# A residual formed when a chunk is normalised, and loaded as the first value of the FFN's sums

### What is the reference?

```python
def _layernorm(x, eps=1e-5):
    return (x - mean(x)) / sqrt(var(x) + eps)
def attn(x, Wq, bq, Wk, bk, Wv, bv):          # causal, one softmax over all scores of a sequence
    scores = where(causal, (x@Wq+bq) @ (x@Wk+bk).T / 32, -1e30)
    e = exp(scores - scores.max())
    return (e / e.sum()) @ (x@Wv + bv)
def ffn(x):                                   # w1, w2 dequantised from 8-bit values and scales
    h = layernorm(x) * ln_gamma + ln_beta
    return x + 0.5 * (silu(h@w1 + fc1_bias) @ w2 + fc2_bias)
xn = _layernorm(x)                            # x: 8 x 2048 x 1024
out = x + attn(xn) + ffn(xn)                  # = x + xn + attention + 0.5 * (...)
```

### Which lines change?

In the first chunk, and as the other chunks are normalised, x + XN is formed in place of x (res): even tiles on VectorE with the bias of the FFN's output, odd tiles on GpSimd. For the first chunk this tile is ACC itself. For the others it is stored to hX (instead of XN), and loaded into ACC when the last sums of the chunk before have been stored (accld). The first block of the FFN then adds to ACC, as all others do; for odd tiles ScalarE adds the bias on the way to TMP, and GpSimd has an addition for the first block too. The loads and additions of x and XN in the last stage (hrld, hx, ht, x0add) go; HFR has five buffers instead of three. VectorE adds an attention output to a tile of HFR once that tile is loaded.

```diff
@@ timetable
-            if k > 0:
-                pool.append((n + 2, "acc", n))
+            pool.append((n + 2, "acc", n))
                 sp.append((n + 3, "accst", ci * ND + g))
+                sp.append((n + 11, "accld", ci * ND + g))
...
-        sp.append((t + 1.5, "xnst", p))
+        if p % 2 == 0:
+            r = at["res", p]
+        else:
+            r = t + 5.8
+            pool.append((r, "res", p))
+        sp.append((r + 2, "rst", p))
...
-                (dve if b % 2 == 0 else pool).append((max(ld + 8.5, t0 + 1.3), "x0add", b))
-                pool.append((ld + 8, "ht", u))
-            sp.append((ld, "hrld", u))
-            pool.append((ld + 6, "hx", u))
@@ VectorE
+        def res(p):
+            c, dt = 3 - p // ND, p % ND
+            w.wait_ge(v_set, 3)
+            w.wait_ge(v_xn, p + 1)
+            vector.scalar_tensor_tensor(XT[c][dt][:], XN[c][p % 2][:], B2[:, dt:dt + 1], XT[c][dt][:],
+                                        ALU.add, ALU.add).then_inc(v_res, 1)
@@ f2
-            if k == 0:
-                w.wait_ge(d_acc[g], 16 * ci)
-                w.wait_ge(v_xu, ND)
-                w.wait_ge(p_f, n + 1)
-                vector.tensor_scalar(ACC[:, g, :], PB[ffn_bank(n)][:], sc, B2[:, g:g + 1], ALU.mult,
-                                     ALU.add).then_inc(v_f2, 1)
+            if K == 0:
+                w.wait_ge(v_res, g // 2 + 1)
+            elif k == 0:
+                w.wait_ge(d_acc[g], 32 * ci)
             else:
                 w.wait_ge(v_f2, n_f2(K - 1, g))
...
+            w.wait_ge(p_f, n + 1)
+            vector.scalar_tensor_tensor(ACC[:, g, :], PB[ffn_bank(n)][:], sc, ACC[:, g, :], ALU.mult,
+                                        ALU.add).then_inc(v_f2, 1)
@@ oev
-            w.wait_ge(g_ht, u - ND + 1)
+            w.wait_ge(d_hf[(u - ND) % 5], 16 * ((u - ND) // 5 + 1))
@@ GpSimd
-        def hx(u):
-            h = n_hx(u) % 2
-            w.wait_ge(d_hr[h], 32 * (n_hx(u) // 2 + 1))
-            gpsimd.tensor_tensor(HRR[h][:], HRR[h][:], HXR[h][:], ALU.add).then_inc(g_hx, 1)
-        def ht(u):
...
-            gpsimd.tensor_tensor(f[:], f[:], HRR[n_hx(u) % 2][:], ALU.add).then_inc(g_ht, 1)
+        def res(p):
+            c, dt = 3 - p // ND, p % ND
+            w.wait_ge(v_xn, p + 1)
+            gpsimd.tensor_tensor(XT[c][dt][:], XN[c][p % 2][:], XT[c][dt][:], ALU.add).then_inc(g_res, 1)
@@ SyncE
+        def accld(i):
+            ci, dt = divmod(i, ND)
+            w.wait_ge(d_acc[dt], 32 * ci + 16)
+            w.wait_ge(d_res[dt % 2], 16 * 4 * (ci + 1))
+            sync.dma_start(out=ACC[:, dt, :], in_=hX_h[2 - ci, dt]).then_inc(d_acc[dt], 16)
-        def hrld(u):
...
-            sync.dma_start(out=HRR[h][:], in_=xT_h[dt, :, c * CW:c * CW + CW]).then_inc(d_hr[h], 16)
-            w.wait_ge(g_hx, n_hx(u) - 1)
-            sync.dma_start(out=HXR[h][:], in_=hX_h[c, dt]).then_inc(d_hr[h], 16)
```

More of the change, by code:

```diff
@@ L220, in timetable @@
         extra += [(t, "xu", p), (t + 0.1, "xn", p), (t + 0.2, "col", p)]
+        if p % 2 == 0:
+            extra.append((t + 0.3, "res", p))
     for q, (kind, a, b) in enumerate(GROUPS):
@@ L251, in timetable @@
         pool.append((t + 2, "hs", p))
-        sp.append((t + 1.5, "xnst", p))
         pool.append((t + 4.5, "xl", p))
-        t = max(t + 8, at["col", p] + 1.5)
+        if p % 2 == 0:
+            r = at["res", p]
[3 more added lines that the diff above has]
+        sp.append((r + 2, "rst", p))
+        t = max(t + 8, at["col", p] + 1.5, r + 1.5)
         act.append((t, "hh", p))
@@ L287, in timetable @@
                 (dve if b % 2 == 0 else pool).append((t0, "o0add", b))
-                ld = GEND[GIDX["O", 1, b] - 1] - 2
-                (dve if b % 2 == 0 else pool).append((max(ld + 8.5, t0 + 1.3), "x0add", b))
-            else:
-                sp.append((ld + 0.2, "hfld", u))
-                pool.append((ld + 8, "ht", u))
+            else:
+                sp.append((ld, "hfld", u))
                 sp.append((at["oev", u] + 1.5, "ost", u))
-            sp.append((ld, "hrld", u))
-            pool.append((ld + 6, "hx", u))
     for i, name in enumerate(("stA", "sqrt", "stB", "sqrt", "stC")):
@@ L408, in build_nc @@
     G_AT = [R_AT[4], R_AT[0], R_AT[0], ST_AT]
-    XT_AT = [[G_AT[c] + 2048 * (i % 2) if c < 3 else ACC_AT + 2048 * i for i in range(ND)] for c in range(4)]
-    XT = [[sb(f"XT{c}{i}", XT_AT[c][i], [128, CW], F32) for i in range(ND)] for c in range(4)]
+    ACC = sb("ACC", ACC_AT, [128, ND, CW], F32)
+    XT = [[sb(f"XT{c}{i}", G_AT[c] + 2048 * i, [128, CW], F32) for i in range(2)] * 4 for c in range(3)]
+    XT.append([ACC[:, i, :] for i in range(ND)])
     XN = [[sb(f"XN{c}{i}", G_AT[c] + 4096 + 2048 * i, [128, CW], F32) for i in range(2)] for c in range(4)]
@@ L422, in build_nc @@
     BVB = sb("BVB", ST_AT + 4096, [128, D], F32)
-    HRR = [sb(f"HRR{i}", ST_AT + 8192 + 2048 * i, [128, CW], F32) for i in range(2)]
-    HFR = [sb(f"HFR{i}", ST_AT + 2048 * i, [128, CW], F32) for i in range(3)]
+    HFR = [sb(f"HFR{i}", ST_AT + 2048 * i, [128, CW], F32) for i in range(5)]
     YP = [sb(f"YP{i}", YP_AT + 2048 * i, [128, CW], F32) for i in range(2)]
@@ L428, in build_nc @@
     Y = [sb(f"Y{i}", Y_AT + 2048 * i, [128, 2, CW], BF16) for i in range(2)]
-    ACC = sb("ACC", ACC_AT, [128, ND, CW], F32)
     H = sb("H", H_AT, [128, ND, 2, CW], BF16)
@@ L476, in build_nc @@
     TMP += [small(f"TMP{i}", [128, CW]) for i in (2, 3)]
-    HXR = [small(f"HXR{i}", [128, CW]) for i in range(2)]
     PB = [nc.alloc_psum_tensor(f"PB{i}", [128, CW], F32).ap() for i in range(8)]
@@ L493, in build_nc @@
     d_q = [ring("d_qa", 2), ring("d_qb", 2)]
-    d_acc, d_out, d_sst = ring("d_acc", ND), ring("d_out", 3), ring("d_sst", 3)
+    d_acc, d_out, d_sst = ring("d_acc", ND), ring("d_out", 5), ring("d_sst", 3)
     d_sld, d_pst, d_p = ring("d_sld", 4), ring("d_pst", 4), ring("d_p", 16)
-    d_wv, d_hr, d_hf = ring("d_wv", 4), ring("d_hr", 2), ring("d_hf", 3)
+    d_wv, d_hf = ring("d_wv", 4), ring("d_hf", 5)
     p_f, p_a, p_n, p_rc, p_row = sem("p_f"), sem("p_a"), sem("p_n"), sem("p_rc"), sem("p_row")
@@ L508, in build_nc @@
     v_set, v_wq, v_ac, v_bn, v_st = sem("v_set"), sem("v_wq"), sem("v_ac"), sem("v_bn"), sem("v_st")
-    v_n, v_xu, v_xn = sem("v_n"), sem("v_xu"), sem("v_xn")
+    v_n, v_xu, v_xn, v_res = sem("v_n"), sem("v_xu"), sem("v_xn"), sem("v_res")
     v_col, v_dg = sem("v_col"), sem("v_dg")
     v_f1, v_f2, v_b, v_mx, v_gm = sem("v_f1"), sem("v_f2"), sem("v_b"), sem("v_mx"), sem("v_gm")
-    v_wv, v_v, v_zs, v_rz, v_o, v_oz, v_x0 = (sem("v_wv"), sem("v_v"), sem("v_zs"), sem("v_rz"),
-                                              sem("v_o"), sem("v_oz"), sem("v_x0"))
+    v_wv, v_v, v_zs, v_rz, v_o, v_oz = (sem("v_wv"), sem("v_v"), sem("v_zs"), sem("v_rz"),
+                                        sem("v_o"), sem("v_oz"))
     g_wk, g_wq, g_hl, g_hs, g_xl = sem("g_wk"), sem("g_wq"), sem("g_hl"), sem("g_hs"), sem("g_xl")
-    g_yl, g_acc, g_hx = sem("g_yl"), sem("g_acc"), sem("g_hx")
-    g_mask, g_gm, g_v, g_pl, g_ht, g_oz, g_x0 = (sem("g_mask"), sem("g_gm"), sem("g_v"), sem("g_pl"),
-                                                 sem("g_ht"), sem("g_oz"), sem("g_x0"))
+    g_yl, g_acc, g_res = sem("g_yl"), sem("g_acc"), sem("g_res")
+    g_mask, g_gm, g_v, g_pl, g_oz = sem("g_mask"), sem("g_gm"), sem("g_v"), sem("g_pl"), sem("g_oz")
     def n_f1d(K, g):
@@ L527, in n_acc @@
     def n_acc(K, dt):
-        ci, fc = divmod(K, NF)
-        return ci * 4 * (NF - 1) + (fc - 1) * 4 + dt // 2 + 1
+        return K * 4 + dt // 2 + 1
     def n_mask(j, c):
@@ L542, in build_nc @@
     STATS = [slice(12, 16), slice(8, 12), slice(0, 8)]
-    def n_hx(u):
-        return 2 * u + 1 if u < ND else 2 * (u - ND) if u < 2 * ND else u
     def ffn_bank(n):
@@ L812, in hh @@
                 w.wait_ge(a_xh, p + 1)
-                w.wait_ge(d_res[p % 2], 16 * (p // 2 + 1))
+                if p % 2 == 0:
+                    w.wait_ge(v_res, p // 2 + 1)
+                else:
+                    w.wait_ge(g_res, p // 2 + 1)
                 dst = HS[c][p % 2][:, 0, :]
@@ L841, in f2 @@
             sc = S2[:, k * 8 + g:k * 8 + g + 1]
+            u = n_acc(K, g) - 1
+            w.wait_ge(v_xn, ND)
+            w.wait_ge(g_hs, ND)
+            w.wait_ge(g_acc, u - 3)
+            w.wait_ge(p_f, n + 1)
             if k == 0:
-                w.wait_ge(d_acc[g], 16 * ci)
-                w.wait_ge(v_xu, ND)
-                w.wait_ge(p_f, n + 1)
-                scalar.activation(ACC[:, g, :], PB[ffn_bank(n)][:], AF.Identity, scale=sc,
+                scalar.activation(TMP[u % 4][:], PB[ffn_bank(n)][:], AF.Identity, scale=sc,
                                   bias=B2[:, g:g + 1]).then_inc(a_f2, 1)
             else:
[L849 to L853, removed]
                 scalar.activation(TMP[u % 4][:], PB[ffn_bank(n)][:], AF.Identity, scale=sc).then_inc(a_f2, 1)
@@ L882, in sev @@
             w.wait_ge(v_col, ND)
```

(108 more changed lines are left out.)

### What did one profiled run look like?

How to read it: one execution, slowest core, us unless ns; L and a number is a source line. 1 busy time by engine, 2 the same in 40 slices (tenths; PEclk the granted TensorE clock), 3 DMA queues, 4 the chain that set the end, 5 groups by cost and what they waited for, 6 DMA issues and landing times.

```text
span 1754.5 us, 31711 instructions; the slowest of 8 cores (1747.1 to 1754.5 us)
## 1 busy us (share of the span) xinstructions
PE 1678.3 (96%) x7869; PEld 783.2 (45%) x8028; DVE 1294.8 (74%) x1805; ACT 911.2 (52%) x1407; POOL 1091.7 (62%) x889
## 2 busy tenths in 40 slices
PE   3899989999999999999999999999998899999998
PEld 1444434444445444444444444444444344444443
DVE  6778988878676997677776777677675676776665
ACT  2345666676554554445444878786444233333333
POOL 2653666667454686455455677777565696666666
PEclk9899999999999999999999999999999899999999
DMA  7517544455425342123226333433116574533223
GB/s 215 166 61 230 200 162 164 163 174 179 150 103 171 109 139 67 49 83 117 71 71 181 100 110 118 132 118 112 49 37 208 173 215 139 175 94 115 81 83 102
DMA packets 115278, 227.43 MB, mean 130 GB/s; under 512 B 14496, under 2 KB 21664, under 8 KB 115104
## 3 DMA queue, kind: packets, MB, share of 16 engines
q1 hardware_dynamic: 115104, 225.40, 40.3%
HBM read 161.39 MB, written 63.96 MB: 128 GB/s over the span
## 4 chain that ended last, share of the span: by engine, by line
PE 88%; DVE 3%; DMA 2%; issue 2%; POOL 2%; ACT 1%; SPq 0%; DVEq 0%; POOLq 0%; ACTq 0%
PE PB L650 12%; PE PB L639 12%; PE PB L640 12%; PE PB L648 12%; PE PB L710 10%; PE PB L728 9%; PE PB L697 9%; PE PB L747 8%; PE PB L575 5%; DMA HXR<-hX 2%; DVE YP L1128 1%; PE PB L585 1%; POOL HRR L1359 0%; DMA XNAT<-x 0%; DVE ROWS L1056 0%
## 5 line engine op out<-in xcount | busy, mean ns | idle before, releaser
L1332 POOL TENSOR_TENSOR ACC<-ACC,TMP 128x512 f32<-128x512 f32 x496 | 636.0, 1284 | 455.6 <-ACT TMP L854 454.7
L1128 DVE SCALAR_TENSOR_TENSOR YP<-PB,CST,YP 128x512 f32<-128x512 f32 x896 | 670.1, 748 | 216.7 <-PE PB L640 173.8
L854 ACT ACTIVATE TMP<-PB,CST 128x512 f32<-128x512 f32 x496 | 339.8, 685 | 651.4 <-PE PB L650 631.2
L1146 DVE SCALAR_TENSOR_TENSOR ACC<-PB,CST,ACC 128x512 f32<-128x512 f32 x496 | 370.5, 747 | 174.0 <-PE PB L650 153.0
L639 PE MATMUL PB<-H,Q 128*128 128x512 bf16 x1004 | 381.7, 380 | 17.4 <-DVE ACC L1146 10.8
L650 PE MATMUL PB<-Y,Q 128*128 128x512 bf16 x1007 | 382.9, 380 | 5.6 <-POOL Y L1321 3.8
L640 PE MATMUL PB<-H,Q 128*128 128x512 bf16 x1003 | 381.1, 380 | 1.7 <-DVE YP L1128 0.7
L648 PE MATMUL PB<-Y,Q 128*128 128x512 bf16 x989 | 375.8, 380 | 4.6 <-DVE YP L1128 3.0
L747 PE MATMUL PB<-PP,VT 128*128 128x512 bf16 (+3 forms) x949 | 263.3, 350 | 0.5
L710 PE MATMUL PB<-XC,BT 128*128 128x512 bf16 (+3 forms) x947 | 257.3, 347 | 0.7
L728 PE MATMUL PB<-WV,XC 128*128 128x512 bf16 x749 | 242.3, 379 | 0.8
(11 more groups left out here) (97 smaller groups left out, 1325.2 us busy)
## 6 DMA issues: line engine op xcount, KB each, us to landing
Q<-hq SPq DMA_DIRECT2D x192, 256.0 KB, 3.0
QST<-q SPq DMA_DIRECT2D x64, 512.0 KB, 4.8
hq<-Q SPq DMA_DIRECT2D x64, 256.0 KB, 2.4
XNAT<-x SPq DMA_DIRECT2D x16, 512.0 KB, 7.4
WST<-wqk SPq DMA_DIRECT2D x16, 512.0 KB, 8.9
XT<-xT SPq DMA_DIRECT2D x32, 256.0 KB, 4.7
hX<-XN SPq DMA_DIRECT2D x32, 256.0 KB, 2.3
HRR<-xT SPq DMA_DIRECT2D x32, 256.0 KB, 3.9
```

Of the source, the lines that this page charges most:

```text
L854: scalar.activation(TMP[u % 4][:], PB[ffn_bank(n)][:], AF.Identity, scale=sc).then_inc(a_f2, 1)
L1128: vector.scalar_tensor_tensor(YP[K % 2][:], PB[ffn_bank(n)][:], S1[:, k * 8 + g:k * 8 + g + 1], YP[K % 2][:], ALU.mult, ALU.add).then_inc( ...
L1146: vector.scalar_tensor_tensor(ACC[:, g, :], PB[ffn_bank(n)][:], sc, ACC[:, g, :], ALU.mult, ALU.add).then_inc(v_f2, 1)
L1332: gpsimd.tensor_tensor(ACC[:, g, :], ACC[:, g, :], TMP[u % 4][:], ALU.add).then_inc(g_acc, 1)
```

### How long did it take before?

| what | value |
|---|---|
| time, median of 3 runs | 1758.83 us (1757.02 to 1758.88) |
| the profiled execution | 1756.1 us, span of the slowest core 1754.5 us |
| spans of the 8 cores | 1747.1 to 1754.5 us, granted clock 0.989 to 0.994 |
| TensorE busy | 1678.3 us, 96% |
| VectorE, ScalarE, GpSimd busy | 1294.8, 911.2 and 1091.7 us |
| DMA | 227.43 MB, 130 GB/s over the span |

### What happened to the run time?

Run time stayed within half a per cent, up by 0.48%.

The kernel became slower: 1766.99 us median against 1758.88 us for the kernel before, measured beside it (5 runs each). The ratio is 1.0048, 95% interval 1.0031 to 1.0066. One run of each kernel took over 2000 us, in the changed one with four cores at a granted clock of 0.85 to 0.86; the ratios here leave such runs out.

A forecast was written before the change was run, and what follows sets the result against it. TensorE was taken to bound the kernel. Some 10 us of idle time and 5 us of clock, less about 2 us for reloads and longer opening, net 13 us: 1758.8 - 13 = 1746 us, range 1740 to 1755 us.

The forecast's parts named there:

- The additions are spread over stretches where these engines have room: 16 residual additions on each of VectorE and GpSimd, and 16 GpSimd first-value additions, would fall where these engines have room.
- About 1.29 us each: The time taken for each added addition, read from the GpSimd rows of the profile.
- A reload is issued 14 positions ahead and should be in time: At chunk boundaries, sums' reloads issue 14 positions before first use, at most 12 us; a load took up to 7.34 us.
- both costs, reloads and longer opening: New reloads of the sums at three chunk boundaries and the longer opening: about 2 us against the gain.
- Eight stores and eight reloads bunch at three boundaries and stop TensorE: Rival: about 3 us stop plus slow clock, 5 to 6 us per boundary, about 1762 us; chance of slower 0.06.
- 15 us come back where the last chunk begins: In the 98 us stretch: some 10 of TensorE's 11.6 us idle time go, and 5 us of clock loss come back.

### Why was the prediction wrong?

**The main cause.** Half of the residual additions, eight on each of VectorE and GpSimd, were put into the opening of the kernel (the first 290 us), where TensorE waits for VectorE. They made the opening about 10 us longer: by the trace it was late by 12.8 us with them and by 3.0 us without them, and without them the kernel took 0.9990 of the time before instead of 1.0048, 10 us less. The reloads of the sums cost another 5.5 us by the trace at the first two chunk boundaries (5.5 of 7.4 us went when only one of 128 rows was reloaded; the time fell by 0.52%, about 9 us, or 4 to 14 us by the outer ends of the two intervals). Taking either away brings the kernel level with the one before. Against this stood 11.7 us won at the third boundary.

**"The additions are spread over stretches where these engines have room": this step failed.** The rows that the prediction gave are of stretches late in the kernel. For the half of the additions behind the opening it held: from 279 to 562 us, where four more of each engine's stand, the trace shows no further loss. In the opening it failed twice. In the 116 us in which the first chunk's FFN begins, the trace of the kernel before had VectorE at 105 us busy, and most of TensorE's waits were for VectorE (10.1 of 11.7 us between 100 and 300 us on one core; in the changed kernel 18.9 of 20.3 us). In the setup ahead of that VectorE had room by its busy share (71% in the last 50 us), but TensorE waits for its last eviction there. An addition moves every eviction behind it in VectorE's fixed order: this wait grew from 2.0 us on all eight cores to 3.5 to 7.8 us, and is 2.0 us again on all eight without the additions. TensorE's waits for the sums of the FFN's first matmul grew from 1.1 to 6.0 us on one core; over the eight cores they were 0.6 to 2.6 us, and became 2.9 to 6.0 us. The granted clock of the 116 us went from 0.97 to 0.99 on the eight cores down to 0.93 to 0.96, so the loss is larger than the waits.

**"About 1.29 us each": right in the mean, too low in the opening.** On one core GpSimd's additions took 1.27 us at the median and VectorE's 1.34 us in the mean, but six of VectorE's eight in the opening took 1.51 to 1.65 us. Its addition reads two tiles in SBUF. The timeline of the changed kernel, in the setup before the FFN (start us, us, engine), has the same instruction once without and once beside GpSimd's work:

```profile
84.53 0.74 DVE L1122 SCALAR_TENSOR_TENSOR ACC<-XN,CST,ACC 128x512 f32<-128x512 f32 x1
...
105.67 1.61 POOL L1307 TENSOR_TENSOR XC<-XN,XC 128x512 bf16<-128x512 f32 x1
...
106.19 1.65 DVE L1122 SCALAR_TENSOR_TENSOR ACC<-XN,CST,ACC 128x512 f32<-128x512 f32 x1
107.47 1.38 POOL L1314 TENSOR_TENSOR H<-HN,H 128x512 bf16<-128x512 f32 x1 [0.18 <-ACT HN L814]
```

It took 0.74 us alone and 1.65 us beside GpSimd. That is the rule of the Trainium skill (SBUF — State Buffer, "Who interferes with whom"): a VectorE instruction with two SBUF inputs contends with a GpSimd instruction that reads SBUF. The trace agrees. With the additions cut to 8 of 512 columns, VectorE's still took 0.45 to 1.14 us beside GpSimd and 0.22 us alone, so much of such a time is a wait for GpSimd and not work. In the opening GpSimd is busy splitting the same tiles, and gets additions of its own.

**"A reload is issued 14 positions ahead and should be in time": true, and beside the point.** TensorE is shown waiting for no reload (the one wait that is shown for one is GpSimd's, 7.6 us on one core at the third boundary). The loads of the FFN's weights landed late beside them: at the first boundary 4.5 us at the median instead of 2.6 with small reloads, 6.91 us in the chain of waits, and TensorE on the slowest core waited 3.2 us for weights at each of the first two boundaries, where the kernel before had no such wait. The forecast set both costs, reloads and longer opening, at 2 us and gave no row for either; by the trace the first two boundaries cost 7.4 us, 5.5 of them by the reloads, and the opening 12.8 us. This is the term of the sum that failed.

**"Eight stores and eight reloads bunch at three boundaries and stop TensorE": the other side named, half right.** They did bunch, and stopped TensorE through the weights and not through the sums, but the first two boundaries cost 2.7 and 4.7 us, not 5 to 6 us each, and the third boundary gave back the same 11.7 us with small reloads as with whole ones. This alone would not have made the kernel slower: without the residual additions, and with the boundaries still 6.7 us late, it took 0.9990 of the time before.

**"15 us come back where the last chunk begins": right in mechanism, somewhat too high.** The loads and additions of x were what held GpSimd there. The idle time went from 11.6 to 4.0 us and the clock from 0.93 to 1.00; by the start of the matmuls 11.7 us came back. With the reloads and the additions cut small and the stores moved, the kernel took 0.9932 of the time before, near what the prediction said of the whole change, because most of the costs that it had left small are left out there.

### What carries over to other kernels?

Work that is moved off one critical stretch lands in another: read the busy time of each engine, and who TensorE waits for, in the stretch that receives it, as carefully as in the one that is relieved. The busy share alone is not enough: where TensorE waits for an engine's last instruction, what is put in front of that instruction costs time even at 71%. For each transfer that is added, look not only at whether it arrives in time, but at which other load shares the DMA engines in those microseconds. An addition of two SBUF tiles on VectorE is priced by its time beside GpSimd, not alone.

### What did the runs show of the hardware?

A VectorE instruction with one input in PSUM and one in SBUF kept its time beside GpSimd: the sums of the FFN's first matmul (L1131) took 0.733 to 0.753 us in all 896 cases on one core, in 560 of them with GpSimd at work for over half of it. The residual addition, with both inputs in SBUF, took 0.74 us in the two cases of that core without GpSimd, and 0.98 to 1.66 us in the 14 with it. Cut to 8 of 512 columns it took 0.22 us in the two without, and 0.45 to 1.14 us in the 14 with it, each of which ended 0.02 to 0.03 us after the end of a GpSimd instruction: one that began at 103.20 us, while GpSimd was at a tile from 102.69 to 104.30 us, ended at 104.32 us. So beside GpSimd fewer columns bought little: the 16 took 13.1 us instead of 21.5.
